# A graph-network tower: the coordinates' graph product from fp16 parts made on GpSimd, and two groups' sums joined

## The chip, the cores and the metric

The kernel runs on one core of a Trainium2 chip. The metric is the device time of one execution in microseconds (us); the time before is the median of three runs. The five engines are TensorE (matrix products; its weight loads are listed apart, as PEld), VectorE (DVE), ScalarE (ACT), GpSimd (POOL) and SyncE (SP, which here only issues transfers). Each works through its own instructions in order and waits on semaphores for the others.

## The reference

128 x 64 = 8192 frames of 75 nodes with 3 coordinates go through a tower of three graph layers, whose output is averaged over the nodes; then follow one attention block and one block of experts on the 8192 tokens.

```
def _layer(x, A, W, b, g, be, m, v, relu):
    x = jnp.einsum('btvc,co->btvo', x, W)
    x = jnp.einsum('uv,btvo->btuo', A, x)
    x = x + b
    x = (x - m) * (g * jax.lax.rsqrt(v + EPS)) + be
    if relu:
        x = jax.nn.relu(x)
    return x
...
x = _layer(x, A, W0, ..., relu=True)     # 3 -> 128
x = _layer(x, A, W1, ..., relu=True)     # 128 -> 128
x = _layer(x, A, W2, ..., relu=False)    # 128 -> 64
return x.mean(axis=2)
```

The change touches the tower alone, and of it the first layer's graph product (A times the raw coordinates) and the average of the second layer's output over the nodes.

## The kernel before, in words

The tower is a loop of 205 iterations of 40 frames. The first layer's graph product is made on the 3 raw coordinates, ahead of the layer's weights. An iteration therefore begins with one small product for the next iteration's 40 frames: `y_product`, fp32, the 75 x 120 coordinates `xcur` as weights and the 75 x 75 transposed matrix `at32` streamed. ScalarE takes the result's high fp16 part `yhi` (`y_high`), VectorE the remainder `ylo` (`y_low`), and SyncE writes both into the rows of `yt` with four transfers per half (`load_y`, L409). SyncE also loads the next `xcur` (L424) as soon as the product that read it is done.

The 40 frames are 8 groups of 5 frames, and each engine has a body of 8 steps `s`, one per group, written out by hand and shifted against each other:

- TensorE at step s: at s = 0 first `y_product` for the next iteration; then `l0` (first layer's weights, group s+3, reads `yt`, L1165), `a_product` (graph product of the second layer, group s+1, L1177), `w1_product` (second layer's weights, group s-1, L1193). At s = 5 `l0` begins with the next iteration's groups and waits for the first half of `yt`. `w1_product` waits for GpSimd's low part of its group.
- ScalarE: `h0_high` (high part of group s+3, L606), for the groups 0 and 3 (`AWAY`) also `h1_away` (L619), at s = 0 `y_high` (L601), and `p_copy` (two copies of group s+1 out of PSUM, L611).
- VectorE: `h0_low` (L873), then the sums over the nodes that `SUMS` lists for this step (`sum_h1`, L896), at s = 0 then `y_low` (L868), and for the groups other than 0 and 3 (`NEAR`) `weigh_h1` (L885).
- GpSimd: `p_low_part` of group s+1 (L478), and at s = 2 and s = 5 `weigh_away` for the groups 0 and 3 (L488).

`SUMS` maps a step to (iteration offset, groups): offset -1 sums groups of the iteration before. Four buffers (`PBUF`, `HBUF`) hold the parts of a group between its makers and readers. After the tower the attention and the experts follow, which the change leaves alone.

Of the kernel before, what the change touches and what calls it, by code (L numbers as in the profile page):

```python
# [29 lines left out]
F16 = mybir.dt.float16  # L30
BF16 = mybir.dt.bfloat16
U32 = mybir.dt.uint32
ALU = mybir.AluOpType
ACT = mybir.ActivationFunctionType
X = mybir.AxisListType.X
# [3 lines left out]
B, T, V, CIN = 128, 64, 75, 3  # L39
# [5 lines left out]
FRAMES = 5  # L45
# [5 lines left out]
STEP = 2 * HALF  # L51
ITERS = -(-TOKENS // STEP)
PADDED = ITERS * STEP
XCOLS = 2 * CIN * HALF
# [13 lines left out]
YTOP, HTOP, ATOP = 2.0 ** 8, 2.0 ** 14, 2.0 ** 14  # L68
PSCALE = 2.0 ** -15
AWAY = [0, 3]  # L70
NEAR = [s for s in range(GROUPS) if s not in AWAY]

SUMS = {1: [(-1, [6, 7])], 2: [(-1, [3])], 4: [(0, [1, 2])], 5: [(0, [0])], 7: [(0, [4, 5])]}
PBUF = 4
HBUF = 4
TINY = 2.0 ** -60
# [24 lines left out]
def build(nc, dram, out):  # L101
    ctx = ExitStack()
    with ctx:
        def sb(name, shape, dt=F32):
            return ctx.enter_context(nc.sbuf_tensor(name, shape, dt))

        def sem(name):
            return ctx.enter_context(nc.semaphore(name))

        bank = [ctx.enter_context(nc.psum_tensor(f"bank{n}", [P, 512], F32)) for n in range(8)]  # L110
# [3 lines left out]
        hbar = sb("hbar", [P, PADDED])  # L114
# [6 lines left out]
        at32 = sb("at32", [V, V])  # L121
# [20 lines left out]
        top = sb("top", [P, 5])  # L142
# [12 lines left out]
        ahi, alo = asplit[:, 0, :], asplit[:, 1, :]  # L155
# [23 lines left out]
        share = sb("share", [P, 1])  # L179

        xcur = sb("xcur", [V, XCOLS])
        yhi = sb("yhi", [XCOLS, V], F16)
        ylo = sb("ylo", [XCOLS, V], F16)
        yt = sb("yt", [YROWS, 2 * YPAD], F16)
# [6 lines left out]
        qaway = sb("qaway", [P, len(AWAY), GROUP])  # L191
        q = sb("q", [P, len(NEAR), GROUP])
# [85 lines left out]
        s_alone = sem("s_alone")  # L278

        xcur_in = sem("xcur_in")  # L280
        y_mm = sem("y_mm")
        y_hi_done = sem("y_hi_done")
        y_split = sem("y_split")
# [8 lines left out]
        q_done = sem("q_done")  # L292
        q_free = sem("q_free")
        away_h1 = sem("away_h1")
        away_q = sem("away_q")
        away_free = sem("away_free")
# [92 lines left out]
        def alone(eng, semaphore, value):  # L389


            eng.wait_ge(semaphore, value)
            eng.sem_inc(s_alone, 1)
# [1 line left out]

        names = ["g0", "beta0", "wsum", "absb", "yb", "pyb", "sx", "isx", "pra", "sa", "isa", "bound", "pb",
                 "t", "it", "wscale", "rs", "g1", "beta1", "nbeta1", "absum", "ipyb", "ipra", "ipb", "tmp",
                 "bm", "pbm", "wb", "pw", "k1", "z1", "p1", "s1", "isz", "p2", "s2", "gb", "pg", "sg", "isy", "sy", "pm", "km", "pn", "kn", "pgw", "kg", "kgi"]
        cols = {n: col[:, k:k + 1] for k, n in enumerate(names)}

        SMALL = [(ident, "ident"), (at32, "at"), (a32, "a"), (w0t, "w0t"), (bn0, "bn0"), (bn1, "bn1"), (w1, "w1")]
# [71 lines left out]
        def _(pool):  # L473
            pool.wait_ge(s_stat, 1)
            pool.partition_all_reduce(top[:, :], stat[:, :], P, bass.bass_isa.ReduceOp.max).then_inc(s_top, 1)
            def p_low_part(G, s):
                pool.wait_ge(p_copied, 2 * G + 2)
                pool.tensor_tensor(ptlo[:, s % PBUF, :], pt[:, s % PBUF, :], pthi[:, s % PBUF, :], ALU.subtract)\  # L478
                    .then_inc(p_low, 1)

            p_low_part(0, 0)

            def weigh_away(i, s):
                k = AWAY.index(s)
                pool.wait_ge(away_h1, i * len(AWAY) + k + 1)
                if not (isinstance(i, int) and i == 0):
                    pool.wait_ge(away_free, (i - 1) * len(AWAY) + k + 1)
                pool.tensor_tensor(qaway[:, k, :], h1away[:, :], abar[:, :, :].rearrange("p f u -> p (f u)"),  # L488
                                   ALU.mult).then_inc(away_q, 1)

            def body(i, first=False, last=False):
                for s in range(GROUPS):
                    if not (last and s + 1 >= GROUPS):
                        p_low_part(i * GROUPS + s + 1, s + 1)
                    if (s - 2) % GROUPS in AWAY and not (first and s < 2):
                        weigh_away(i if s >= 2 else i - 1, (s - 2) % GROUPS)

            body(0, first=True)
            with pool.Fori(1, ITERS - 1) as i:
                body(i)  # L500
            body(ITERS - 1, last=True)

            pool.wait_ge(s_wstat, 1)
# [94 lines left out]
        def _(act):  # L598
            def y_high(i):
                act.wait_ge(y_mm, i + 1)  # L600
                act.activation(yhi[:, :], bank[6][0:XCOLS, 0:V], ACT.Copy, scale=cols["sx"][0:XCOLS, :])\  # L601
                   .then_inc(y_hi_done, 1)

            def h0_high(G, s):
# [22 lines left out]
            act.activation(root[:, :], vareps[:, :], ACT.Sqrt).then_inc(s_root, 1)  # L627
            act.wait_ge(s_sx, 1)
            y_high(0)
            act.wait_ge(y_hi_done, 1)  # L630
            load_y(act, 0, high)
# [99 lines left out]
        def _(v):  # L731
            links = [0]

            def link(ins):
                links[0] += 1
                ins.then_inc(s_chain, 1)
                v.wait_ge(s_chain, links[0])

            c = cols
# [100 lines left out]
            v.wait_ge(s_w0t, 1)  # L840
            v.tensor_copy(w0x[:, :], bank[7][0:YFEATS, 0:C // 2].bitcast(F16)).then_inc(s_w0x, 1)
            link(v.tensor_scalar(c["isa"], c["pra"], 1.0 / ATOP, None, ALU.mult))
            link(v.tensor_tensor(c["rs"], c["it"], c["isa"], ALU.mult))

            link(v.scalar_tensor_tensor(c["bm"], top[:, 3:4], c["yb"], top[:, 4:5], ALU.mult, ALU.add))
# [19 lines left out]

            def y_low(i):
                v.wait_ge(y_hi_done, i + 1)
                v.scalar_tensor_tensor(ylo[:, :], bank[6][0:XCOLS, 0:V], c["sx"][0:XCOLS, :], yhi[:, :],  # L868
                                       ALU.mult, ALU.subtract).then_inc(y_split, 1)

            def h0_low(G, s):
                v.wait_ge(hi_done, G + 1)
                v.scalar_tensor_tensor(h0lo[:, s % HBUF, :], bank[s % 2][0:BLOCK, 0:BLOCKS * C], 0.0, h0hi[:, s % HBUF, :],  # L873
                                       ALU.max, ALU.subtract).then_inc(split_done, 1)
# [5 lines left out]
            def weigh_h1(i, s):  # L880

                v.wait_ge(w1_done, i * GROUPS + s + 1)
                if not (isinstance(i, int) and i == 0):
                    v.wait_ge(q_free, (i - 1) * len(NEAR) + NEAR.index(s) + 1)
                v.scalar_tensor_tensor(q[:, NEAR.index(s), :], bank[4 + s % 2][:, 0:GROUP], c["nbeta1"],  # L885
                                       abar[:, :, :].rearrange("p f u -> p (f u)"), ALU.max, ALU.mult)\
                 .then_inc(q_done, 1)

            def sum_h1(i, groups):
                n = len(groups)  # L890
                frames = hbar[:, bass.ds(i * STEP + groups[0] * FRAMES, n * FRAMES)]
                for mine, src, made, done in ((AWAY, qaway, away_q, away_free), (NEAR, q, q_done, q_free)):
                    if groups[0] in mine:
                        k = mine.index(groups[0])
                        v.wait_ge(made, i * len(mine) + k + n)
                        v.tensor_reduce(frames, src[:, k:k + n, :].rearrange("p g (f u) -> p (g f) u", u=V), X, ALU.add)\  # L896
                         .then_inc(done, n)

            def body(i, first=False, last=False):


                for s in range(GROUPS):
                    before = (i - 1, GROUPS - 1) if s == 0 else (i, s - 1)
                    if not (last and s + 3 >= GROUPS):
                        h0_low(i * GROUPS + s + 3, s + 3)
                    for offset, groups in SUMS.get(s, []):
                        if not (first and offset < 0):
# [10 lines left out]
            weigh_h1(ITERS - 1, GROUPS - 1)  # L918
            for step in SUMS:
                for offset, groups in SUMS[step]:  # L920
                    if offset < 0:
                        sum_h1(ITERS - 1, groups)
# [135 lines left out]
            n = [0]  # L1058
# [96 lines left out]
        @block.tensor  # L1155
        def _(pe):
            def y_product(i):
                pe.wait_ge(xcur_in, 16 * i + 16)
                pe.matmul(bank[6][0:XCOLS, 0:V], xcur[:, :], at32[:, :], start=True, stop=True).then_inc(y_mm, 1)  # L1159

            def l0(s):
                half, r = s % GROUPS // STACK, s % STACK
# [50 lines left out]
            def body(i, first=False, last=False):  # L1213
                for s in range(GROUPS):
                    G = i * GROUPS + s
                    if s == 0 and not last:
                        y_product(i + 1)
                    if not (last and s + 1 >= GROUPS):
                        pe.wait_ge(split_done, G + 2)
                    if s == 1:  # L1220
                        pe.wait_ge(yt_in[1], 64 * (i + 1))
                    if s == 5 and not last:
                        pe.wait_ge(yt_in[0], 64 * (i + 2))
                    if not (last and s + 3 >= GROUPS):
                        l0(s + 3)
                    if not (last and s + 1 >= GROUPS):
                        if not (first and s == 0):
                            pe.wait_ge(p_copied, 2 * G)
                        a_product(s + 1)
                    if not (first and s == 0):  # L1230
                        w1_product(*((i - 1, GROUPS - 1) if s == 0 else (i, s - 1)))
# [181 lines left out]
```

## Time and profile before

| | |
|---|---|
| median of 3 runs | 2835.41 us (2833.31 to 2838.62) |
| the profiled execution | 2837.59 us, span from first to last instruction 2835.8 us |
| busy share of the span | TensorE 93%, weight loads 76%, VectorE 94%, ScalarE 90%, GpSimd 70% |
| mean granted clock of TensorE | 0.974 of 2.4 GHz |
| the tower's loop | from about 70 us to about 2350 us of the span |

A trace shows for each instruction its start and its length; the lengths of successive instructions of one engine overlap, so what one costs its engine is the distance to the next start. "Idle before" is time in which an engine had nothing to do, with the work that ended it. Names are those of the program, with buffer numbers left out; `xs` is one large buffer that is used for many things in the later stages.

### The profile page before, as it was taken

To read this page: it belongs to the slowest core of one execution; us is meant where nothing else is said; L and a number is where in the kernel's file an instruction comes from. 1 tells how busy PE (TensorE), PEld (TensorE's weight loads), DVE (VectorE), ACT (ScalarE), POOL (GpSimd) and SP (SyncE) were. 2 spreads that over 40 slices of the span, in tenths; PEclk is the share of its full clock that TensorE was granted. 3 is DMA by queue.
4 is the path that set the end of the run, shared out by engine and by line. 5 is a ranking of instruction groups with operands and counts; after the bars stand their busy time and mean duration, and the time that the engine had idled before them with its cause. 6 is when DMAs were issued, how large, how long until landed. Compare 5 with 4: busy or idle time off the path is not lost.

```text
span 2835.8 us, 98367 instructions
## 1 busy us (share of the span) xinstructions
PE 2634.9 (93%) x29483; PEld 2141.3 (76%) x29483; DVE 2664.4 (94%) x5192; ACT 2563.5 (90%) x6133; POOL 1980.7 (70%) x2248
## 2 busy tenths in 40 slices
PE   0999999999999999999999999999999995867877
PEld 0888888888888888888888888888888884634444
DVE  7999999999999999999999999999999997669998
ACT  0999999999999999999999999999999993459998
POOL 0788788788887888878878888788887883522222
PEclk9999999999999999999999999999999996679999
DMA  6000000000000000000000000000000000000000
GB/s 143 10 10 10 10 10 10 10 10 10 10 9 10 10 10 10 10 10 10 10 10 10 10 10 9 10 10 10 10 10 10 10 9 1 0 1 7 7 7 8
DMA packets 150717, 34.59 MB, mean 12 GB/s; under 512 B 148299, under 2 KB 148811, under 8 KB 150567
## 3 DMA queue, kind: packets, MB, share of 16 engines
q1 hardware_dynamic: 149399, 33.69, 6.2%
q10 hardware_dynamic: 1296, 0.63, 0.1%
q8 instruction: 10, 0.16, 0.0%
q14 instruction: 12, 0.10, 0.0%
HBM read 9.87 MB, written 2.10 MB: 4 GB/s over the span
## 4 chain that ended last, share of the span: by engine, by line
PE 82%; issue 9%; POOL 4%; DVE 2%; SPq 1%; DMA 1%; ACT 1%; POOLq 0%; DVEq 0%; ACTq 0%
PE bank L1177 40%; PE bank L1193 28%; PE bank L1165 11%; POOL xs L572 2%; PE bank L1159 1%; DMA xcur<-xs 1%; PE bank L1252 1%; PE bank L1287 1%; PE bank L1259 0%; POOL xs L579 0%; SPq L420 0%; POOL xs L581 0%; POOL xs L514 0%; POOL xs L533 0%; SPq L446 0%
## 5 line engine op out<-in xcount | busy, mean ns | idle before, releaser
L478 POOL TENSOR_TENSOR ptlo<-pt,pthi 128x375 f16<-128x375 f32 x1640 | 1459.9, 902 | 473.4 <-ACT pthi L611 473.2
L1177 PE MATMUL bank<-ablk,h0hi 125*128 125x150 f16 (+1 forms) x9840 | 1294.1, 239 | 0.9 <-DVE h0lo L873 0.9
L1177 PE MATMUL bank<-ablk,h0lo 125*128 125x150 f16 (+1 forms) x4920 | 1129.3, 239 | 0.0
L873 DVE SCALAR_TENSOR_TENSOR h0lo<-bank,h0hi 125x384 f16<-125x384 f32 x1640 | 905.9, 552 | 69.4 <-ACT h0hi L606 12.8
L611 ACT ACTIVATE pt<-bank 128x375 f32<-128x375 f32 x1640 | 803.0, 490 | 76.1 <-PE bank L1177 3.4
L606 ACT ACTIVATE h0hi<-bank 125x384 f16<-125x384 f32 x1640 | 829.0, 506 | 16.4 <-PE bank L1165 16.4
L1177 PEld LDWEIGHTS bank<-ablk,h0hi 125*128 125x128 f16 x9840 | 838.8, 97 | 4.4 <-DVE h0lo L873 1.2
L611 ACT ACTIVATE pthi<-bank 128x375 f16<-128x375 f32 x1640 | 800.0, 488 | 0.0
L885 DVE SCALAR_TENSOR_TENSOR q<-bank,col,abar 128x375 f32<-128x375 f32 x1230 | 738.9, 601 | 1.1 <-PE bank L1193 0.9
L1165 PEld LDWEIGHTS bank<-w0b,yt 72*128 72x128 f16 x4920 | 400.4, 100 | 230.5 <-DMA yt<-ylo 66.8
L896 DVE TENSOR_REDUCE hbar<-q 128x750 f32 (+1 forms) x615 | 568.4, 924 | 0.2
L1165 PE MATMUL bank<-w0b,yt 72*128 72x128 f16 x4920 | 547.7, 219 | 12.0 <-DMA w0b<-w0x 11.7
L1193 PE MATMUL bank<-pthi,w1shi 128*128 128x375 f16 x1640 | 531.6, 324 | 1.3 <-POOL ptlo L478 1.3
L1193 PE MATMUL bank<-ptlo,w1shi 128*128 128x375 f16 x1640 | 528.9, 323 | 0.0
L1193 PE MATMUL bank<-pthi,w1slo 128*128 128x375 f16 x1640 | 527.8, 322 | 0.0
L1177 PEld LDWEIGHTS bank<-ablk,h0lo 125*128 125x128 f16 x4920 | 472.2, 96 | 2.9
L488 POOL TENSOR_TENSOR qaway<-h1away,abar 128x375 f32<-128x375 f32 x410 | 403.9, 985 | 0.0
L619 ACT ACTIVATE h1away<-bank,col 128x375 f32<-128x375 f32 x410 | 241.3, 588 | 0.0
L1193 PEld LDWEIGHTS bank<-ptlo,w1shi 128*128 128x128 f16 x1640 | 158.5, 97 | 104.1 <-issue 0.2
L1351 PEld LDWEIGHTS bank<-xs 128*128 128x128 f16 x3072 | 114.8, 98 | 139.9 <-DVE xs L1128 129.9
L896 DVE TENSOR_REDUCE hbar<-qaway 128x375 f32 (+1 forms) x410 | 218.9, 534 | 0.0
L572 POOL TENSOR_TENSOR xs<-xs 128x512 f32<-128x512 f32 x48 | 60.6, 1263 | 224.9 <-DVE xs L1138 224.9
(226 smaller groups left out, 2198.8 us busy)
## 6 DMA issues: line engine op xcount, KB each, us to landing
yt<-yhi SPq DMA_DIRECT2D x816, 8.8 KB
yt<-ylo SPq DMA_DIRECT2D x816, 8.8 KB
xs<-in_x SPq DMA_DIRECT2D x20, 360.4 KB, 19.1
xcur<-xs SPq DMA_DIRECT2D x205, 35.2 KB, 2.2
out<-xs SPq DMA_DIRECT2D x16, 128.0 KB, 2.0
ew<-in_ew SPq DMA_DIRECT2D x3, 512.0 KB
bn1row<-in_bn1t ACTq DMA_DIRECT2D x1, 320.0 KB, 4.6
bn2row<-in_bn2t ACTq DMA_DIRECT2D x1, 160.0 KB, 6.6
```

The lines of the kernel that those rows point to most:

```text
L478: pool.tensor_tensor(ptlo[:, s % PBUF, :], pt[:, s % PBUF, :], pthi[:, s % PBUF, :], ALU.subtract)\
L488: pool.tensor_tensor(qaway[:, k, :], h1away[:, :], abar[:, :, :].rearrange("p f u -> p (f u)"), ALU.mult).then_inc(away_q, 1)
L572: pool.tensor_tensor(part(0), part(0), part(k), ALU.add).then_inc(d_pool, 1)
L606: act.activation(h0hi[:, s % HBUF, :], bank[s % 2][0:BLOCK, 0:BLOCKS * C], ACT.Relu).then_inc(hi_done, 1)
L611: act.activation(dst[:, s % PBUF, :], bank[2 + s % 2][:, 0:GROUP], ACT.Copy, scale=PSCALE)\
L619: act.activation(h1away[:, :], bank[4 + s % 2][:, 0:GROUP], ACT.Relu, bias=cols["beta1"])\
L873: v.scalar_tensor_tensor(h0lo[:, s % HBUF, :], bank[s % 2][0:BLOCK, 0:BLOCKS * C], 0.0, h0hi[:, s % HBUF, :], ALU.max, ALU.subtract).then_ ...
L885: v.scalar_tensor_tensor(q[:, NEAR.index(s), :], bank[4 + s % 2][:, 0:GROUP], c["nbeta1"], abar[:, :, :].rearrange("p f u -> p (f u)"), AL ...
L896: v.tensor_reduce(frames, src[:, k:k + n, :].rearrange("p g (f u) -> p (g f) u", u=V), X, ALU.add)\
L1165: mm = pe.matmul(bank[s % 2][:, b * C:(b + 1) * C], yt[:, n:n + P], w0b[:, r * C:(r + 1) * C], start=True, stop=True, skip_group_check=True)
L1177: mm = pe.matmul(bank[2 + s % 2][:, c0:c0 + width], h[:, s % HBUF, b * C:(b + 1) * C], a[0:BLOCK, ABASE[b]:ABASE[b] + width], start=first, ...
L1193: mm = pe.matmul(bank[4 + s % 2][:, 0:GROUP], w[:, :], p[:, s % PBUF, :], start=(w is w1shi and p is pthi), stop=(p is ptlo))
```

## The change

In the tower's loop, `y_product` reads two fp16 parts of the coordinates and the two fp16 parts of the matrix that the second layer has anyway (`ahi`, `alo`): three fp16 products instead of one in fp32. The parts are made on GpSimd, for the iteration after the next: a scaling at step 3 (`x_scale`), the high part at step 4, the low part at step 6, each behind that step's `p_low_part`. `y_product` waits for the low part (`x_low`) instead of the transfer of `xcur`. The first product, ahead of the loop, stays in fp32. `y_high` and `y_low` use another scale (`sy2`), which VectorE works out in the set-up.

The second part: the sums of the groups 0 and 3, which stood at step 5 of their own iteration and at step 2 of the next as two operations, are one operation at step 0 of the next iteration. `weigh_away` then waits for the one sum of the iteration before.

```
-SUMS = {1: [(-1, [6, 7])], 2: [(-1, [3])], 4: [(0, [1, 2])], 5: [(0, [0])], 7: [(0, [4, 5])]}
+SUMS = {0: [(-1, AWAY)], 1: [(-1, [6, 7])], 4: [(0, [1, 2])], 7: [(0, [4, 5])]}
...
@@ GpSimd
+            def x_scale(n):
+                alone(pool, xcur_in, 16 * n + 16)
+                pool.tensor_scalar(xscaled[:, :], xcur[:, :], cols["xscale"][0:V, :], None, ALU.mult).then_inc(x_scaled, 1)
+
+            def x_high_part(n):
+                alone(pool, x_scaled, n)
+                pool.tensor_copy(xhi[:, :], xscaled[:, :]).then_inc(x_high, 1)
+
+            def x_low_part(n):
+                pool.wait_ge(x_high, n)
+                pool.tensor_tensor(xlo[:, :], xscaled[:, :], xhi[:, :], ALU.subtract).then_inc(x_low, 1)
+
+            pool.wait_ge(s_xscale, 1)
+            x_scale(1)
+            x_high_part(1)
+            x_low_part(1)
             p_low_part(0, 0)
...
-                    pool.wait_ge(away_free, (i - 1) * len(AWAY) + k + 1)
+                    pool.wait_ge(away_free, i * len(AWAY))
...
-            def body(i, first=False, last=False):
+            def body(i, first=False, last=False, closing=False):
                 for s in range(GROUPS):
                     if not (last and s + 1 >= GROUPS):
                         p_low_part(i * GROUPS + s + 1, s + 1)
+                    if not (last or closing):
+                        if s == 3:
+                            x_scale(i + 2)
+                        if s == 4:
+                            x_high_part(i + 2)
+                        if s == 6:
+                            x_low_part(i + 2)
                     if (s - 2) % GROUPS in AWAY and not (first and s < 2):
                         weigh_away(i if s >= 2 else i - 1, (s - 2) % GROUPS)
...
@@ VectorE, set-up
+            power_of_two(c["px"], top[:, 0:1])
+            link(v.reciprocal(c["xscale"], c["px"]))
+            link(v.tensor_scalar(c["xscale"], c["xscale"], HTOP, None, ALU.mult))
+            v.sem_inc(s_xscale, 1)
+            link(v.tensor_scalar(c["sy2"], c["px"], 1.0 / HTOP, c["isa"], ALU.mult, ALU.mult))
+            link(v.tensor_tensor(c["sy2"], c["sy2"], c["sx"], ALU.mult))
...
@@ VectorE, sum_h1
+                if groups is AWAY:
+                    v.wait_ge(away_q, i * n + n)
+                    span = hbar[:, bass.ds(i * STEP, (AWAY[1] + 1) * FRAMES)].rearrange("p (g f) -> p g f", f=FRAMES)
+                    v.tensor_reduce(span[:, AWAY[0]:AWAY[1] + 1:AWAY[1] - AWAY[0], :],
+                                    qaway[:, :, :].rearrange("p g (f u) -> p g f u", u=V), X, ALU.add).then_inc(away_free, n)
...
@@ TensorE
             def y_product(i):
-                pe.wait_ge(xcur_in, 16 * i + 16)
-                pe.matmul(bank[6][0:XCOLS, 0:V], xcur[:, :], at32[:, :], start=True, stop=True).then_inc(y_mm, 1)
+                if isinstance(i, int) and i == 0:
+                    pe.wait_ge(xcur_in, 16)
+                    mm = pe.matmul(bank[6][0:XCOLS, 0:V], xcur[:, :], at32[:, :], start=True, stop=True)
+                else:
+                    pe.wait_ge(x_low, i)
+                    for x, a in ((xhi, ahi), (xhi, alo), (xlo, ahi)):
+                        mm = pe.matmul(bank[6][0:XCOLS, 0:V], x[:, :], a, start=(x is xhi and a is ahi), stop=(x is xlo))
+                mm.then_inc(y_mm, 1)
```

## Rows read from the trace of the kernel before

**Rows 1.** Busy time by stretch: PE, PEld, DVE, ACT, POOL; granted clock, DMA share, GB/s.
```profile
1000.00:1500.00 500.00, 500.00 (x5494) 420.32 (x5493) 487.48 (x902) 483.97 (x1217) 401.33 (x452) 1.00 0.06 10
...
2600.00:2800.00 200.00, 159.36 (x2438) 88.72 (x2438) 183.34 (x269) 198.44 (x300) 56.44 (x54) 1.00 0.03 7
```

**Rows 2.** The graph product's line, 500 to 2000 us: ns min/median/max, first and last start.
```profile
L1159 PEld LDWEIGHTS bank<-at,xcur x270: 181/183/185, 504.5 to 1992.6; 75*120 75x120 f32 x135
```

**Rows 3.** TensorE's timeline in one iteration: start, length, engine, line, operation, count.
```profile
1004.33 0.33 PE L1159 MATMUL bank<-at,xcur 75*120 75x75 f32 x2
1004.50 0.33 PE L1165 MATMUL bank<-w0b,yt 72*128 72x128 f16 x3
...
1009.87 0.33 PE L1165 MATMUL bank<-w0b,yt 72*128 72x128 f16 x3
...
1011.30 0.34 PE L1165 MATMUL bank<-w0b,yt 72*128 72x128 f16 x3
...
1012.10 0.23 PE L1177 MATMUL bank<-ablk,h0lo 125*128 125x150 f16 x1
1012.26 0.33 PE L1193 MATMUL bank<-pthi,w1shi 128*128 128x375 f16 x1
```

**Rows 4.** Waits of 500 to 2000 us: total us, times, longest.
```profile
PEld bank L1165 <- DMA yt<-ylo: 44.5, 136, 0.3
```

**Rows 5.** GpSimd's timeline in the same iteration.
```profile
1004.19 1.76 POOL L478 TENSOR_TENSOR ptlo<-pt,pthi 128x375 f16<-128x375 f32 x2
...
1009.43 0.90 POOL L478 TENSOR_TENSOR ptlo<-pt,pthi 128x375 f16<-128x375 f32 x1 [0.69 <-ACT pthi L611]
1010.29 0.98 POOL L488 TENSOR_TENSOR qaway<-h1away,abar 128x375 f32<-128x375 f32 x1
1011.22 1.76 POOL L478 TENSOR_TENSOR ptlo<-pt,pthi 128x375 f16<-128x375 f32 x2
1013.52 0.90 POOL L478 TENSOR_TENSOR ptlo<-pt,pthi 128x375 f16<-128x375 f32 x1 [0.53 <-ACT pthi L611]
...
1015.32 0.91 POOL L478 TENSOR_TENSOR ptlo<-pt,pthi 128x375 f16<-128x375 f32 x1
```

**Rows 6.** Groups by line and shape, whole span: count, busy us, mean ns, idle before.
```profile
L478 POOL TENSOR_TENSOR ptlo<-pt,pthi 128x375 f16<-128x375 f32 x1640 | 1459.9, 902 | 473.4 <-ACT pthi L611 473.2
...
L546 POOL TENSOR_TENSOR xs<-xs 128x256 f16<-128x256 f32 x16 | 10.7, 671 | 8.4 <-ACT xs L705 8.4
...
L551 POOL COPY xs<-hbar 128x512 f32<-128x512 f32 x8 | 4.9, 628 | 0.0
...
L803 DVE TENSOR_SCALAR col<-col 128x1 uint32<-128x1 uint32 x11 | 1.7, 153 | 0.4
```

**Rows 7.** VectorE's timeline around the start of an iteration.
```profile
1004.51 0.92 DVE L896 TENSOR_REDUCE hbar<-q 128x750 f32 x1
1005.35 0.60 DVE L885 SCALAR_TENSOR_TENSOR q<-bank,col,abar 128x375 f32<-128x375 f32 x1
1005.86 0.55 DVE L873 SCALAR_TENSOR_TENSOR h0lo<-bank,h0hi 125x384 f16<-125x384 f32 x1
1006.33 0.28 DVE L868 SCALAR_TENSOR_TENSOR ylo<-bank,col,yhi 120x75 f16<-120x75 f32 x1
```

**Rows 8.** ScalarE's timeline in the same iteration.
```profile
1004.87 0.49 ACT L606 ACTIVATE h0hi<-bank 125x384 f16<-125x384 f32 x1
...
1011.73 0.50 ACT L606 ACTIVATE h0hi<-bank 125x384 f16<-125x384 f32 x1
...
1012.92 0.52 ACT L611 ACTIVATE pthi<-bank 128x375 f16<-128x375 f32 x1
```

**Rows 9.** SyncE's timeline: the transfers of the first half.
```profile
1006.73 1.59 SPq L409 DMA_DIRECT2D yt<-yhi  x2
1008.37 1.57 SPq L409 DMA_DIRECT2D yt<-ylo  x2
```

**Rows 10.** The chain that ended last, set-up: its last transfer (start, length).
```profile
64.62 1.85 DMA w0b<-w0x
```

More of the change, by code:

```diff
@@ L181, in build @@
         xcur = sb("xcur", [V, XCOLS])
+        xscaled = sb("xscaled", [V, XCOLS])
+        xhi = sb("xhi", [V, XCOLS], F16)
+        xlo = sb("xlo", [V, XCOLS], F16)
         yhi = sb("yhi", [XCOLS, V], F16)
@@ L280, in build @@
         xcur_in = sem("xcur_in")
+        s_xscale = sem("s_xscale")
+        x_scaled = sem("x_scaled")
+        x_high = sem("x_high")
+        x_low = sem("x_low")
         y_mm = sem("y_mm")
@@ L397, in build @@
                  "t", "it", "wscale", "rs", "g1", "beta1", "nbeta1", "absum", "ipyb", "ipra", "ipb", "tmp",
-                 "bm", "pbm", "wb", "pw", "k1", "z1", "p1", "s1", "isz", "p2", "s2", "gb", "pg", "sg", "isy", "sy", "pm", "km", "pn", "kn", "pgw", "kg", "kgi"]
+                 "bm", "pbm", "wb", "pw", "k1", "z1", "p1", "s1", "isz", "p2", "s2", "gb", "pg", "sg", "isy", "sy", "pm", "km", "pn", "kn", "pgw", "kg", "kgi", "px", "xscale", "sy2"]
         cols = {n: col[:, k:k + 1] for k, n in enumerate(names)}
@@ L498, in _ @@
             body(0, first=True)
-            with pool.Fori(1, ITERS - 1) as i:
+            with pool.Fori(1, ITERS - 2) as i:
                 body(i)
+            body(ITERS - 2, closing=True)
             body(ITERS - 1, last=True)
@@ L600, in y_high @@
                 act.wait_ge(y_mm, i + 1)
-                act.activation(yhi[:, :], bank[6][0:XCOLS, 0:V], ACT.Copy, scale=cols["sx"][0:XCOLS, :])\
+                unit = "sx" if isinstance(i, int) and i == 0 else "sy2"
+                act.activation(yhi[:, :], bank[6][0:XCOLS, 0:V], ACT.Copy, scale=cols[unit][0:XCOLS, :])\
                    .then_inc(y_hi_done, 1)
@@ L867, in y_low @@
                 v.wait_ge(y_hi_done, i + 1)
-                v.scalar_tensor_tensor(ylo[:, :], bank[6][0:XCOLS, 0:V], c["sx"][0:XCOLS, :], yhi[:, :],
+                v.scalar_tensor_tensor(ylo[:, :], bank[6][0:XCOLS, 0:V], c["sy2"][0:XCOLS, :], yhi[:, :],
                                        ALU.mult, ALU.subtract).then_inc(y_split, 1)
@@ L890, in sum_h1 @@
                 n = len(groups)
[L891 to L897, printed above, removed]
+                if groups is AWAY:
[4 more added lines that the diff above has]
+                else:
+                    k = NEAR.index(groups[0])
+                    v.wait_ge(q_done, i * len(NEAR) + k + n)
+                    v.tensor_reduce(hbar[:, bass.ds(i * STEP + groups[0] * FRAMES, n * FRAMES)],
+                                    q[:, k:k + n, :].rearrange("p g (f u) -> p (g f) u", u=V), X, ALU.add)\
+                     .then_inc(q_free, n)
             def body(i, first=False, last=False):
@@ L1157, in y_product @@
             def y_product(i):
-                pe.wait_ge(xcur_in, 16 * i + 16)
-                pe.matmul(bank[6][0:XCOLS, 0:V], xcur[:, :], at32[:, :], start=True, stop=True).then_inc(y_mm, 1)
+                if isinstance(i, int) and i == 0:
+                    pe.wait_ge(xcur_in, 16)
+                    mm = pe.matmul(bank[6][0:XCOLS, 0:V], xcur[:, :], at32[:, :], start=True, stop=True)
+                else:
+                    pe.wait_ge(x_low, i)
+                    for x, a in ((xhi, ahi), (xhi, alo), (xlo, ahi)):
+                        mm = pe.matmul(bank[6][0:XCOLS, 0:V], x[:, :], a, start=(x is xhi and a is ahi), stop=(x is xlo))
+                mm.then_inc(y_mm, 1)
             def l0(s):
```

## The prediction, on record before the changed kernel ran

> **What bounds the kernel now.** Start with the windows. In a steady stretch of the tower TensorE is busy all of 500 us at the full 2.4 GHz (granted clock 1.00); VectorE and ScalarE are busy 97%, GpSimd 80% [rows 1]. So TensorE sets the pace, and any wait put on it lengthens the run directly. The list of the graph product's own line gives the pace: its first and last start, 1488.1 us apart with the last pair's second load 0.16 after its first, hold 134 periods, so one iteration takes 11.10 us [rows 2].
>
> TensorE's timeline shows what is in it [rows 3]. I count from Y, the start of the graph product (1004.33). The product holds TensorE for 0.17 (to 1004.50). Then each of the eight steps takes (1009.87 - 1004.50) / 4 = 1.343. Twice TensorE is late: step 5 starts at 1011.30 where 1011.21 was possible, and the weight product of group 4 at 1012.26 where 1012.17 was (the product before it starts at 1012.10 and takes about 0.07). 0.17 + 8 x 1.343 + 0.18 = 11.09, which closes. The first lateness is the transfer of the split coordinates: the weight loads wait 0.33 for it each time, of which 0.09 reaches the products [rows 4]. The second is GpSimd: the low part of group 4 starts at 1011.22 and takes 0.90, and TensorE starts 0.14 after its end [rows 5]. Two chains beside TensorE have therefore no slack, and the change adds work to both.
>
> **Where the new GpSimd work stands.** GpSimd's order in an iteration, from its timeline [rows 5]: low part 3 at Y+5.10, weighing of group 0 at 5.96, low part 4 at 6.89, low part 5 right behind it, then an idle stretch until low part 6 at 9.19 (it waits for ScalarE's copy), weighing of group 3, low part 7 at 10.99, that is 0.12 before the next product starts at 11.10. The change puts the scaling behind low part 4, the high part behind low part 5, and the low part of x behind low part 7. TensorE asks for exactly this low part before the next graph product, at the head of step 0. Nothing else may pass it on TensorE: the whole next iteration is queued behind that wait. Even with no other change GpSimd would begin the new operation at 10.99 + 0.88 = 11.87, after TensorE wants to start. (Two low parts in a row take 1.76, so 0.88 each.)
>
> **Prices.** No row has these three operations; their size is 120 columns. Two-input operations writing fp16 take 671 ns for 256 columns and 902 for 375, 1.94 ns a column; a copy of 512 takes 628 [rows 6].
> - Low part of x (two inputs): along that line 671 - 136 x 1.94 = 407. Bounds: 290 (902 x 120/375) and 671 (the 256 row). I take 0.41.
> - Scaling and high part (one input): bounds 0.15 (628 x 120/512) and 0.41. I take 0.30 and 0.25, between the copy and the two-input line. They fill an idle stretch: GpSimd reaches low part 6 at 6.89 + 0.88 + 0.30 + 0.88 + 0.25 = 9.20, where the copy is awaited until 9.19 anyway. Without that cover they would cost their 0.55.
> - Graph product: three fp16 products of 75 columns for two fp32 ones. Below: three first-layer products of 128 columns take the 0.17 between 1004.50 and the next line's start, so 75 columns 0.10. Above: each fp32 pair of load and product takes 0.085 in the trace, three 0.26. I take 0.14, nearer to the fp16 row: 0.03 saved.
>
> The Trainium skill (TensorE: Matmul & The Clock Gate, on weight-path modes and fast weight load) says the fast load is on only for full 128-column weights that aren't fp32; these weights have 120 columns. With that page's estimate of columns / 1.2 ns for a load, three would take 0.30, and by it the sum below would be 0.16 longer a period, an estimate of some 3212 us; no row here has a 120-column fp16 load.
>
> **The second edit.** The sums of the groups 0 and 3 stood at steps 5 and 2 of VectorE, as two operations of 375; now one of 750 stands at step 0 ahead of the low part of y. VectorE saves a little in total, which buys nothing since TensorE is not waiting for its total. But the low part of y is what the coordinate transfer waits for. On VectorE's timeline [rows 7] an h0 low part takes 0.47 to the next start, a sum of 750 0.84, and y's low part starts at Y+2.00, late because the weighing of group 6 holds VectorE until 1.53. With TensorE held at Y by GpSimd that weighing is done earlier, so the h0 low part follows ScalarE's high part (starts 0.54, takes 0.49 [rows 8]) at 1.07; then the sum at 1.54; then y's low part at 2.38. That is 0.38 later than now. SyncE then issues four transfers of about 0.79 each, from 1006.73 on [rows 9], and nothing shortens those. Step 5 can therefore start at 6.97 + 0.38 = 7.35 instead of 6.97, where TensorE would be ready at 0.14 + 5 x 1.343 = 6.86: a wait of 0.49 instead of 0.09. Behind step 5's first product stand ScalarE's high part of group 8 (Y+7.40, 0.09 behind the product's end) and the copies of group 6 (their second at 8.59) [rows 8]; all move by 0.38, and so does GpSimd's low part 6, to 9.57.
>
> **The sum.** Low part 6 at 9.57; from there to low part 7 takes 1.80 (1013.52 to 1015.32); low part 7 takes 0.88; x's low part 0.41; hand-over 0.14: the next graph product starts at 9.57 + 1.80 + 0.88 + 0.41 + 0.14 = 12.80. TensorE would have been there at 7.35 + 3 x 1.343 = 11.38, so it stands idle 1.42 in each iteration. The old wait of 0.09 for group 4's low part goes, since step 5 is later. The other orders hold: VectorE's h0 low part 4 ends near 3.6 and is wanted at 4.2.
>
> The period grows by 12.80 - 11.10 = 1.70. The first wait with nothing ahead of it is for the second fp16 product; 203 periods lie between the 204 fp16 products, so 203 x 1.70 = 345. The set-up gets six small VectorE operations of about 0.15 [rows 6]: above 1.2 with their hand-overs, below nothing, because its end is a transfer that landed at 66.5 [rows 10]; I take nothing. The start, the last iteration and the later stages keep their times.
>
> The profiled execution took 2837.6 (span 2835.8 and 1.8 around it), 2.2 over the median. 2837.6 + 345 - 2.2 = 3180.
>
> **Rivals.**
> 1. Only GpSimd's chain grows (15%). If y's low part is not later, low part 6 stays at 9.19 and the period is 12.42: 203 x 1.32 = 268, 3103 us. For it: the 0.38 is the difference of two chains on VectorE. Against it: the transfer has no slack today.
> 2. The fp16 product saves nothing (10%): its weight loads pace it at the 0.26 of three fp32 pairs. All behind Y moves by 0.12: 203 x 0.12 = 24, 3204 us. For it: the load of a product cannot begin under a running product while TensorE stands at the wait. Beside it stands the skill's rule named above.
> 3. The other side: faster (3%). Were x's low part ready when TensorE comes, the product shortened by up to 0.07 and both 0.09 waits gone with VectorE's relief, the period would be 10.85: 203 x -0.25 = -51, 2785 us. It decides at Y+11.0: GpSimd would have to start low part 7 by about 9.6, not 10.99. Its low part 6 alone waits for ScalarE until 9.19, so the trace speaks against it.
> 4. The clock (4%): if the idle 1.42 a period made TensorE drop to 1.2 GHz, each step would take nearly twice as long and the time could pass 3500. Against it: in the last stage TensorE is busy 80% of 200 us at granted clock 1.00 [rows 1]; here (12.80 - 1.42 - 0.49) / 12.80 = 85%.
>
> **How the numbers follow.** My forecast has 68%: 3180, its own range 3140 to 3215 by the bounds of x's low part. Cheapest: rival 1 with 0.29 for the low part and 0.10 for the product, 12.42 - 0.12 - 0.04 = 12.26, 235 us more, 3070. Dearest of the sum: 0.67 and 0.26, 12.80 + 0.26 + 0.12 = 13.18, 422 more, 3257. The range of 3080 to 3240 leaves out the ends of these and the rivals 3 and 4. Slower by over 0.2%, about what a measurement here can tell from no change, holds everything but rival 3: 0.96; faster 0.03; no change 0.01, a cancelling for which I see no mechanism.
>
> **What will show it.** In the profile of the changed kernel: TensorE's weight loads of the graph product wait for GpSimd's low part of x, 203 times, 1.2 to 1.6 us each, the longest wait of the page; the wait for y's transfer grows from 0.33 to about 0.7; the graph product starts every 12.8 us; TensorE's busy share in the tower falls to about 85%, at clock 1.00; GpSimd's low part of x takes 0.3 to 0.5. If that operation is waited for but shorter than 0.2 or longer than 0.7, a price is wrong. If the wait for the transfer does not grow, rival 1 holds. If TensorE does not wait for GpSimd at all, the reading of the order is wrong and with it the whole forecast.

## The result: 11% slower, and the profile after

The changed kernel takes 3149.59 us (median of 4 runs, 3147.09 to 3150.91) against 2834.36 of the kernel before in the same runs: a ratio of 1.1108, 95% interval 1.1089 to 1.1127. The prediction had 3180, in a range of 3080 to 3240, and slower. The profiled execution has a span of 3145.3 us at a mean clock of 0.976.

Line numbers have moved: L485 is GpSimd's low part of a group, L511 its weighing, L490, L494 and L498 the scaling, high part and low part of x; L1206 is the graph product, L1213 the first layer; L638 is ScalarE's high part and L643 its copy; L911 is VectorE's h0 low part, L932 the joined sum, L906 y's low part. In the runs further down the numbers move again; there the names of the tiles tell which operation it is. The waits of the whole span (total us, times, longest), against [rows 4]:

```profile
PEld bank L1206 <- POOL xlo L498: 295.3, 203, 1.6
...
PEld bank L1213 <- DMA yt<-ylo: 140.0, 203, 1.0
```

Two waits of the weight loads, each once in every one of 203 periods: on average 1.45 us for the low part of x, which did not exist before, and 0.69 for the transfer, which was 0.33. TensorE's timeline shows the same period as [rows 3], from one graph product to the next:

```profile
1004.69 0.30 PE L1206 MATMUL bank<-asplit,xhi 75*120 75x75 f16 x2 [1.07 <-POOL xlo L498]
1004.82 0.22 PE L1206 MATMUL bank<-asplit,xlo 75*120 75x75 f16 x1
1004.88 0.34 PE L1213 MATMUL bank<-w0b,yt 72*128 72x128 f16 x3
...
1010.25 0.33 PE L1213 MATMUL bank<-w0b,yt 72*128 72x128 f16 x3
1012.05 0.34 PE L1213 MATMUL bank<-w0b,yt 72*128 72x128 f16 x3 [0.30 <-DMA yt<-ylo]
...
1014.74 0.33 PE L1213 MATMUL bank<-w0b,yt 72*128 72x128 f16 x3
1017.32 0.30 PE L1206 MATMUL bank<-asplit,xhi 75*120 75x75 f16 x2 [1.07 <-POOL xlo L498]
```

With Y = 1004.69 the next product starts at Y+12.63. The product holds TensorE for 0.19. Step 5 starts at 7.36, where 0.19 + 5 x 1.343 = 6.90 was possible: 0.46 lost. TensorE is ready for the next product at 1014.74 + 1.343 = 1016.08 and starts at 1017.32: 1.24 lost. The list of this line gives the mean: first and last start 1478.8 us apart for 118 products, 117 periods, so 12.64. 203 x (12.64 - 11.10) = 313 of the 315.2 us measured.

GpSimd's timeline of this period answers to [rows 5]:

```profile
1009.81 0.90 POOL L485 TENSOR_TENSOR ptlo<-pt,pthi 128x375 f16<-128x375 f32 x1 [0.69 <-ACT pthi L643]
1010.66 0.98 POOL L511 TENSOR_TENSOR qaway<-h1away,abar 128x375 f32<-128x375 f32 x1
1011.60 0.91 POOL L485 TENSOR_TENSOR ptlo<-pt,pthi 128x375 f16<-128x375 f32 x1
1012.48 0.59 POOL L490 TENSOR_SCALAR xscaled<-xcur,col 75x120 f32<-75x120 f32 x1
1013.03 0.91 POOL L485 TENSOR_TENSOR ptlo<-pt,pthi 128x375 f16<-128x375 f32 x1
1013.88 0.29 POOL L494 CAST xhi<-xscaled 75x120 f16<-75x120 f32 x1
1014.21 0.89 POOL L485 TENSOR_TENSOR ptlo<-pt,pthi 128x375 f16<-128x375 f32 x1
1015.06 0.98 POOL L511 TENSOR_TENSOR qaway<-h1away,abar 128x375 f32<-128x375 f32 x1
1016.00 0.89 POOL L485 TENSOR_TENSOR ptlo<-pt,pthi 128x375 f16<-128x375 f32 x1
1016.86 0.40 POOL L498 TENSOR_TENSOR xlo<-xscaled,xhi 75x120 f16<-75x120 f32 x1
```

From low part 3 on GpSimd is never idle for more than 0.04: its order alone carries the chain to x's low part, and 0.06 behind that TensorE starts. But ScalarE's copy for low part 6 (the row at 1014.21) ends at about the same moment as the high part of x, 1014.13 against 1014.17:

```profile
1013.63 0.50 ACT L643 ACTIVATE pthi<-bank 128x375 f16<-128x375 f32 x1
```

That copy stands behind step 5 in ScalarE's order, and step 5 waits for the transfer, which VectorE's low part of y sets off. VectorE's rows answer to [rows 7]:

```profile
1005.77 0.56 DVE L911 SCALAR_TENSOR_TENSOR h0lo<-bank,h0hi 125x384 f16<-125x384 f32 x1 [0.70 <-ACT h0hi L638]
1006.25 0.92 DVE L932 TENSOR_REDUCE hbar<-qaway 128x750 f32 x1
1007.09 0.29 DVE L906 SCALAR_TENSOR_TENSOR ylo<-bank,col,yhi 120x75 f16<-120x75 f32 x1
```

The h0 low part starts at Y+1.08, the sum at 1.56, y's low part at 2.40 (before: 2.00).

So the trace alone leaves a question open: two chains, GpSimd's own order and the late transfer, meet at low part 6. Which of them costs what?

### The profile page after: what moved, and what is told of

It reads as the page before. It is cut to its first block, busy times and chain, and to the rows that moved or that the text cites. A ratio compares the mean times of both kernels' runs of the same rounds, so it can differ in the third digit from the quotient of the medians.

```text
span 3145.3 us, 99383 instructions
## 1 busy us (share of the span) xinstructions
PE 2663.9 (85%) x29687; PEld 2116.1 (67%) x29687; DVE 2708.8 (86%) x4993; ACT 2603.6 (83%) x6133; POOL 2216.0 (70%) x2860
## 4 chain that ended last, share of the span: by engine, by line
issue 46%; POOL 44%; POOLq 3%; DVE 2%; PE 2%; SPq 1%; DMA 1%; ACT 1%; DVEq 0%; ACTq 0%
POOL ptlo L485 29%; POOL qaway L511 5%; POOL xscaled L490 4%; POOL xs L603 2%; POOL xhi L494 2%; POOLq L484 2%; POOL xlo L498 1%; DMA xcur<-xs 1%; PE bank L1300 1%; POOLq L508 0%; PE bank L1307 0%; POOL xs L610 0%; SPq L427 0%; POOL xs L612 0%; PE bank L1335 0%
## 5 line engine op out<-in xcount | busy, mean ns | idle before, releaser
L485 POOL TENSOR_TENSOR ptlo<-pt,pthi 128x375 f16<-128x375 f32 x1640 | 1473.2, 898 | 531.5 <-ACT pthi L643 520.5
L911 DVE SCALAR_TENSOR_TENSOR h0lo<-bank,h0hi 125x384 f16<-125x384 f32 x1640 | 910.6, 555 | 295.3 <-ACT h0hi L638 250.7
L638 ACT ACTIVATE h0hi<-bank 125x384 f16<-125x384 f32 x1640 | 825.1, 503 | 293.5 <-PE bank L1213 293.5
L643 ACT ACTIVATE pt<-bank 128x375 f32<-128x375 f32 x1640 | 797.5, 486 | 67.7 <-PE bank L1225 3.0
L643 ACT ACTIVATE pthi<-bank 128x375 f16<-128x375 f32 x1640 | 797.4, 486 | 0.0
L1213 PE MATMUL bank<-w0b,yt 72*128 72x128 f16 x4920 | 548.8, 220 | 73.0 <-DMA yt<-ylo 62.9
L1213 PEld LDWEIGHTS bank<-w0b,yt 72*128 72x128 f16 x4920 | 390.9, 99 | 302.4 <-DMA yt<-ylo 140.0
L511 POOL TENSOR_TENSOR qaway<-h1away,abar 128x375 f32<-128x375 f32 x410 | 401.9, 980 | 0.0
L1206 PE MATMUL bank<-asplit,xhi 75*120 75x75 f16 x408 | 61.4, 235 | 218.1 <-POOL xlo L498 218.1
L1206 PEld LDWEIGHTS bank<-asplit,xhi 75*120 75x120 f16 x408 | 37.8, 131 | 295.3 <-POOL xlo L498 295.3
```

What stands on the lines that cost most here:

```text
L638: act.activation(h0hi[:, s % HBUF, :], bank[s % 2][0:BLOCK, 0:BLOCKS * C], ACT.Relu).then_inc(hi_done, 1)
L643: act.activation(dst[:, s % PBUF, :], bank[2 + s % 2][:, 0:GROUP], ACT.Copy, scale=PSCALE)\
L1213: mm = pe.matmul(bank[s % 2][:, b * C:(b + 1) * C], yt[:, n:n + P], w0b[:, r * C:(r + 1) * C], start=True, stop=True, skip_group_check=True)
```

## The experiments

Ratios are to the kernel before in the same runs, with 95% intervals. "Theory A" is each time the reading held when that experiment was set up; its text says what it is. The kernel before took 2834 us in the runs of the changed kernel and 2837 to 2839 in those of the experiments, so a difference in us between the two sets is uncertain by about 4; the ratios take this out.

**The fp16 parts without the joined sum.**

```
-SUMS = {0: [(-1, AWAY)], 1: [(-1, [6, 7])], 4: [(0, [1, 2])], 7: [(0, [4, 5])]}
+SUMS = {1: [(-1, [6, 7])], 2: [(-1, [3])], 4: [(0, [1, 2])], 5: [(0, [0])], 7: [(0, [4, 5])]}
...
-                    pool.wait_ge(away_free, i * len(AWAY))
+                    pool.wait_ge(away_free, (i - 1) * len(AWAY) + k + 1)
```

> The fp16 parts and the fp16 graph product as in the change, the sums of groups 0 and 3 as before. Theory A (two chains arrive together at GpSimd's low part 6: ScalarE's copy at Y+9.52 and GpSimd's own scaling and high part at Y+9.5, so taking one away changes nothing): period 12.6, 3145 us, within 8 us of the changed kernel. Theory B (as predicted: the coordinate transfer, late by the joined sum, sets low part 6): low part 6 at 9.21, period 12.32, some 63 us under the changed kernel, 3087. Under both, TensorE's wait for the transfer at step 5 is gone.

3135.09 us, ratio 1.1043 (1.1025 to 1.1061). The transfer wait is gone from the list of waits, and with it 14.5 us (18 by the ratios): more than the 8 of theory A, far from the 63 of theory B. The wait for x's low part takes a part of what was freed:

```profile
PEld bank L1202 <- POOL xlo L498: 186.2, 119, 1.6
```

1.56 each, against 1.45. Of the 0.46 that TensorE lost at step 5 it now loses 0.28 ahead of the weight products of groups 4 and 5 in that step and the next (1009.12 where 1008.92 was possible, 1010.55 where 1010.47 was), since GpSimd's low parts for them start no earlier (Y+6.93 and 8.36, in the changed kernel 6.91 and 8.34). What sets low part 6 now is GpSimd's own order alone. In the period that starts at Y = 1001.16 ScalarE's copy ends at Y+9.13, and low part 6 (the last of these rows, the first is the graph product) still starts only at Y+9.46, right behind the high part of x:

```profile
1001.16 0.30 PE L1202 MATMUL bank<-asplit,xhi 75*120 75x75 f16 x2 [1.19 <-POOL xlo L498]
...
1009.77 0.52 ACT L643 ACTIVATE pthi<-bank 128x375 f16<-128x375 f32 x1
...
1010.37 0.28 POOL L494 CAST xhi<-xscaled 75x120 f16<-75x120 f32 x1
1010.62 0.89 POOL L485 TENSOR_TENSOR ptlo<-pt,pthi 128x375 f16<-128x375 f32 x1
```

That is 0.06 earlier than in the changed kernel, 203 x 0.06 = 12 us.

**The change without the scaling.**

```
-            def x_scale(n): ...
...
             def x_high_part(n):
-                alone(pool, x_scaled, n)
-                pool.tensor_copy(xhi[:, :], xscaled[:, :]).then_inc(x_high, 1)
+                alone(pool, xcur_in, 16 * n + 16)
+                pool.tensor_copy(xhi[:, :], xcur[:, :]).then_inc(x_high, 1)
...
-                        if s == 3:
-                            x_scale(i + 2)
...
```

> The changed kernel without its scaling on GpSimd: the fp16 parts are made from the unscaled coordinates, at the same steps 4 and 6, and the scale of the result is changed to match, so the same product is computed. It takes 0.55 us off GpSimd in each period, ahead of low part 6. Theory A: no change, 3145 to 3150 us, since ScalarE's copy still arrives at 9.5; GpSimd idles there instead. Theory B': GpSimd's work alone sets the period: 0.5 less a period, 100 us less, 3045.

3151.28 us, ratio 1.1105 (1.1086 to 1.1123): 0.55 us less work for GpSimd in each period, and nothing won. It idles in front of low part 6 instead:

```profile
1002.38 0.29 POOL L490 CAST xhi<-xcur 75x120 f16<-75x120 f32 x1
1003.30 0.90 POOL L485 TENSOR_TENSOR ptlo<-pt,pthi 128x375 f16<-128x375 f32 x1 [0.63 <-ACT pthi L636]
```

**Both taken away**, the two edits above in one kernel.

> Both taken away: no scaling on GpSimd and the sums as before. Theory A: now low part 6 starts at 9.21 and the period is 9.21 + 1.79 + 0.86 + 0.40 + 0.06 = 12.32: 3087 us, though each of the two alone gives nothing. Rival: the two are independent, and the sum of their two single effects comes out.

3084.8 us, ratio 1.0869 (1.0851 to 1.0887): 65 us under the change (68 by the ratios), where the two alone gave 14 (18) and none. The two chains really are parallel. Low part 6 starts at 1004.15, and the period's Y is the next product's 1007.26 less one period of 12.32: at Y+9.21, as theory A had it:

```profile
1004.15 0.90 POOL L485 TENSOR_TENSOR ptlo<-pt,pthi 128x375 f16<-128x375 f32 x1 [0.30 <-ACT pthi L636]
...
1007.26 0.30 PE L1191 MATMUL bank<-asplit,xhi 75*120 75x75 f16 x2 [1.03 <-POOL xlo L494]
```

What remains is 246 us over the kernel before. By the reading it is the place of x's low part behind low part 7, and the runs that move it test this.

**The joined sum alone**, with the fp32 product. The edit is the change's second part by itself.

```
-SUMS = {1: [(-1, [6, 7])], 2: [(-1, [3])], 4: [(0, [1, 2])], 5: [(0, [0])], 7: [(0, [4, 5])]}
+SUMS = {0: [(-1, AWAY)], 1: [(-1, [6, 7])], 4: [(0, [1, 2])], 7: [(0, [4, 5])]}
```

> The joined sum at step 0 alone, with the fp32 graph product. Theory A: TensorE no longer stands still ahead of the product, so VectorE has not caught up, and y's low part is late by the whole 0.84 of the sum: the first-layer product of step 5 starts at Y+7.81, the period is 7.81 + 3 x 1.343 = 11.84, 203 x 0.74 = 150 us more, 2985 us. Rival B: late by 0.38 only, as in the changed kernel: period 11.40, 2895 us. Rival C: hidden, 2834.

2993.09 us, ratio 1.0547 (1.0529 to 1.0564). TensorE's timeline:

```profile
1006.08 0.34 PE L1163 MATMUL bank<-at,xcur 75*120 75x75 f32 x2
...
1013.91 0.34 PE L1169 MATMUL bank<-w0b,yt 72*128 72x128 f16 x3 [0.79 <-DMA yt<-ylo]
...
1025.79 0.34 PE L1169 MATMUL bank<-w0b,yt 72*128 72x128 f16 x3 [0.80 <-DMA yt<-ylo]
```

Step 5 at Y+7.83 and a period of 11.88, where theory A had 7.81 and 11.84. Y's low part starts at Y+2.84, 0.84 later than the 2.00 of before:

```profile
1008.92 0.29 DVE L868 SCALAR_TENSOR_TENSOR ylo<-bank,col,yhi 120x75 f16<-120x75 f32 x1
```

An edit that saves VectorE a little work costs 5.5% by its place, 154 us. In the full change it is worth only the 14.5 us by which the run without it was quicker: the rest hides behind the stall for x's low part.

**The three operations moved** to steps where GpSimd idled, the joined sum left at step 0.

```
-                        if s == 3:
+                        if s == 0:
                             x_scale(i + 2)
-                        if s == 4:
+                        if s == 1:
                             x_high_part(i + 2)
-                        if s == 6:
+                        if s == 4:
                             x_low_part(i + 2)
```

> The changed kernel with GpSimd's scaling, high part and low part of x moved from steps 3, 4 and 6 to steps 0, 1 and 4, where GpSimd idled before the change; the joined sum stays at step 0. Theory A (order, not work: nothing of the three then stands between ScalarE's copies and the product): no wait of TensorE for the low part of x; what is left is the transfer wait of the joined sum alone, period 11.9, 2990 us. Rival: GpSimd's added 1.2 us of work cost wherever they stand, period 12.2 or more, over 3050 us.

2992.29 us, ratio 1.0548 (1.0532 to 1.0564): the same as the joined sum alone. The wait for x's low part is gone from the list of waits though GpSimd does the same work.

**Moved, and the sums as before.**

> As the run with the early parts, and the sums of groups 0 and 3 back at steps 5 and 2: only the fp16 product and its three operations are left, none waited for. Theory A: no wait at all, and the fp16 product takes what its weight loads allow, 0.19 against 0.17 for fp32: period 11.12, 2834 to 2842 us, the same as before. Rival: its loads hide under the product before it and it takes 0.10 to 0.13: period 11.05, 2823 to 2830 us, faster by 0.2 to 0.4%. A second rival: GpSimd's added work still costs, over 2850.

2830.63 us, ratio 0.9977 (0.9968 to 0.9986). The product:

```profile
1011.80 0.26 PE L1202 MATMUL bank<-asplit,xhi 75*120 75x75 f16 x2
1011.88 0.22 PE L1202 MATMUL bank<-asplit,xlo 75*120 75x75 f16 x1
1011.94 0.34 PE L1209 MATMUL bank<-w0b,yt 72*128 72x128 f16 x3
```

0.14 (1011.80 to 1011.94), so theory A was wrong on this point, and the rival's 0.10 to 0.13 was nearly it. The first loads show what differs from the 0.19 of the changed kernel, there first and then here:

```profile
1017.32 0.18 PEld L1206 LDWEIGHTS bank<-asplit,xhi 75*120 75x120 f16 x2 [1.45 <-POOL xlo L498]
```
```profile
1011.64 0.29 PEld L1202 LDWEIGHTS bank<-asplit,xhi 75*120 75x120 f16 x2
```

In the changed kernel the load waits and begins with the product (1017.32); here it begins 0.16 ahead of it. The time agrees: 203 x 0.03 = 6 of the 7.4 us won. This is the whole worth of the fp16 product in that form.

**Moved, and the joined sum at step 2**, behind y's low part.

```
-SUMS = {0: [(-1, AWAY)], 1: [(-1, [6, 7])], 4: [(0, [1, 2])], 7: [(0, [4, 5])]}
+SUMS = {1: [(-1, [6, 7])], 2: [(-1, AWAY)], 4: [(0, [1, 2])], 7: [(0, [4, 5])]}
```

> Early parts, and the joined sum moved from step 0 to step 2, behind y's low part. Theory A: y's low part is no longer behind the sum, the transfer wait returns to 0.09, and the time is that of the run with the early parts and the old sums, within 6 us: joining costs nothing there. Rival: any sum of 750 between steps 7 and 2 makes VectorE late for TensorE: over 2850 us.

2832.16 us, ratio 0.998 (0.9971 to 0.9989), within 2 us of the run before. Joining is free there, and wins nothing either: VectorE's total was not what TensorE waited for.

**Moved, old sums, and the parts padded to 128 columns.**

```
-        xhi = sb("xhi", [V, XCOLS], F16)
-        xlo = sb("xlo", [V, XCOLS], F16)
+        xhi = sb("xhi", [V, P], F16)
+        xlo = sb("xlo", [V, P], F16)
...
-                        mm = pe.matmul(bank[6][0:XCOLS, 0:V], x[:, :], a, ...)
+                        mm = pe.matmul(bank[6][:, 0:V], x[:, :], a, ...)
```

> As the run with the early parts and the old sums, with the fp16 parts padded from 120 to 128 columns (eight columns of zeros, rows of the result that nothing reads). Theory A (the weight loads of 120 columns pace the three fp16 products at 0.065 each, and 128 columns load faster, 97 against 131 ns as the first-layer loads do): 0.05 to 0.08 less a period, 10 to 16 us under that run. Rival: the products are paced by their columns or by something else: no difference.

2824.9 us, ratio 0.9959 (0.9945 to 0.9972). The loads' own lines, 120 columns (in the run "Moved, and the sums as before") and then 128 (this one), ns min/median/max, and the product with 128:

```profile
L1202 PEld LDWEIGHTS bank<-asplit,xhi x272: 132/134/135, 502.5 to 1997.0; 75*120 75x120 f16 x136
```
```profile
L1204 PEld LDWEIGHTS bank<-asplit,xhi x272: 96/98/100, 500.7 to 1990.2; 75*128 75x128 f16 x136
```
```profile
1008.32 0.24 PE L1204 MATMUL bank<-asplit,xhi 75*128 75x75 f16 x2
1008.39 0.20 PE L1204 MATMUL bank<-asplit,xlo 75*128 75x75 f16 x1
1008.42 0.33 PE L1211 MATMUL bank<-w0b,yt 72*128 72x128 f16 x3
```

More columns load in less time, and the product shrinks from 0.14 to 0.10. 5.7 us are won over the run with 120 columns (203 x 0.04 = 8 by these rows) instead of the 10 to 16 expected, which had been counted from 0.19. The Trainium skill (TensorE: Matmul & The Clock Gate, on fast weight load) says the fast load is on only for full 128-column weights that aren't fp32. These two runs agree: 132 to 135 ns at 120 columns, 96 to 100 at 128.

**Y's low part first**, in the kernel before.

```
                     before = (i - 1, GROUPS - 1) if s == 0 else (i, s - 1)
+                    if s == 0 and not last:
+                        y_low(i + 1)
                     if not (last and s + 3 >= GROUPS):
                         h0_low(i * GROUPS + s + 3, s + 3)
```

> The kernel before with one line moved: at step 0 VectorE makes y's low part ahead of the h0 low part instead of behind it, so the coordinate transfer starts some 0.47 us earlier and the 0.09 wait for it at step 5 goes. Theory A: nothing is won, within 5 us, since the weight product of group 4 in the same step waits for GpSimd's low part, whose time does not move: that wait grows from 0.09 to 0.18. Rival: the waits are independent and 203 x 0.09 = 18 us are won, 2818.

2836.72 us, ratio 0.9996 (0.9987 to 1.0005): nothing. Step 5, and the weight product of group 4 in it:

```profile
1005.08 0.33 PE L1159 MATMUL bank<-at,xcur 75*120 75x75 f32 x2
...
1011.96 0.33 PE L1165 MATMUL bank<-w0b,yt 72*128 72x128 f16 x3
...
1012.75 0.23 PE L1177 MATMUL bank<-ablk,h0lo 125*128 125x150 f16 x1
1013.01 0.33 PE L1193 MATMUL bank<-pthi,w1shi 128*128 128x375 f16 x1
```

Step 5 starts at Y+6.88 without a wait (before: 6.97), and the weight product at Y+7.93 as before: it waits 0.19 instead of 0.09. The first wait of this step is worth nothing while the second, whose end stands still, follows it. The other way round, the second made shorter and the first left, was not tried.

**The quickest form of the product**: padded, without scaling, the parts at steps 0 and 1, old sums, y's low part first. It leaves out the scaling, so the parts no longer adapt to the size of the coordinates as they do in the change. Of the edit, what the runs above do not show:

```
...
+                        if s == 0:
+                            x_high_part(i + 2)
+                        if s == 1:
+                            x_low_part(i + 2)
...
```

> What the runs point to as the quickest form of the fp16 product: parts padded to 128 columns, made without scaling at steps 0 and 1 of GpSimd, the sums as before, and y's low part first at step 0. Theory A: as the padded run with early parts, 2821 to 2828 us, 0.4% under before: the product's 0.07 a period is all there is to win. Rival: with the transfer wait gone as well 18 us more, 2807.

2824.09 us, ratio 0.9952 (0.9938 to 0.9965), the lowest of all and 13 us under the kernel before. It can't be told from the padded run (2824.9): y's low part first and the missing scaling add nothing that shows.

## Why the prediction was right, and where its steps were off

- **What bounds and what is queued where**: right. TensorE set the pace, and the low part of x stood where the order put it, behind low part 7. Waits at the foretold places, 203 of each, 1.45 (foretold 1.2 to 1.6) and 0.69 (about 0.7). The early parts show it from the other side: same work, no wait.
- **The sum's path, term by term** (foretold, measured): low part 6 at 9.57, 9.52; to low part 7 1.80, 1.79; to x's low part 0.88, 0.86; that 0.41, 0.40; hand-over 0.14, 0.06. Together 12.80 and 12.63: 203 x 0.17 = 35 us, where the forecast was 30 us too high. The hand-over (from the end of GpSimd's operation to TensorE's start) is the largest miss: the 0.14 was taken from a weight product that waited for GpSimd, and the graph product started after 0.06. Why the two differ, no run shows.
- **The price of the scaling**: wrong, and outside its bounds. "Bounds 0.15 and 0.41 ... I take 0.30"; the group's mean is 587 ns for 120 columns, more than the two-input operation of that size (407). The high part (285 ns, foretold 0.25) and x's low part (407, foretold 407) fitted. The three groups of the changed kernel, 500 to 2000 us (count, busy us, mean ns, idle before):

```profile
L490 POOL TENSOR_SCALAR xscaled<-xcur,col 75x120 f32<-75x120 f32 x119 | 69.9, 587 | 0.0
L498 POOL TENSOR_TENSOR xlo<-xscaled,xhi 75x120 f16<-75x120 f32 x118 | 48.1, 407 | 0.0
L494 POOL CAST xhi<-xscaled 75x120 f16<-75x120 f32 x119 | 34.0, 285 | 0.0
```

- **What sets low part 6**: half wrong. The prediction had GpSimd arrive at 9.20 and wait for ScalarE's copy until 9.57. With the true price both arrive at 9.5: the copy ends at 9.44, the high part of x at 9.48. That the forecast did not suffer is luck: the scaling's 0.25 too little just filled the gap that the late copy left, and much more would have moved low part 6. Rival 1 did suffer: it took 3103 us for the case that the transfer is not late, and that run took 3135, because GpSimd's own order then decides. Only with the scaling gone too does 3085 come out.
- **The joined sum**: right within 0.02. Y's low part was foretold at 2.38 (2.40) and step 5 at 7.35 (7.36), and the argument that VectorE catches up during the stall was tested by taking the stall away: then the full 0.84 shows.
- **The product**: 0.14 was taken, and 0.19 came, between the bounds of 0.10 and 0.26, so rival 2 was partly at work. The loads, which no longer hide, make the product 0.05 longer than where they do (0.14); 203 x 0.05 = 10 us is an estimate of their cost, if all behind the product moves with it, and no run measures it in this kernel. By the estimate of the Trainium skill (TensorE: Matmul & The Clock Gate, on weight loads) of columns / 1.2 ns for a load, which the prediction quotes, the three loads would have taken 0.30. The trace does not agree: the rows list 131 to 135 ns for each load, more than its 100, but the loads overlap, and the product took 0.19.
- **TensorE's busy share**: foretold at about 85%, 89% in the tower, since the listed lengths of products run on into the waits: counted by starts TensorE loses 1.24 and 0.46 a period, listed as idle are 1.07 and 0.30. The clock stayed at 1.00, as foretold:

```profile
1000.00:1500.00 500.00, 445.05 (x4866) 364.64 (x4864) 436.22 (x751) 432.85 (x1068) 398.23 (x516) 1.00 0.05 9
```

- **Its own range**: "3140 to 3215 by the bounds of x's low part" does not follow from its figures. From 0.29 to 0.67 for that operation instead of 0.41 the time goes from 3156 to 3233. The measured 3149.6 lies under that, since the hand-over and other terms of the sum came out smaller.

The added VectorE operations of the set-up were not tried by themselves; all that the periods leave unexplained of the 315 us is about 2.

## What to carry to other kernels

The three operations added to an engine with idle time cost nothing at one place in its order and about 300 us at another (old sums, 2830.63 against 3135.09): ask which instruction a new one is queued behind, when that one ends, and who asks for the result first. Before pricing the removal of a wait, look for the second chain that ends at the same instruction: taking away one of the two chains here gave 14 us or none, both together 65. The first of two waits in one step was worth nothing here as long as the later one's end stood still. A product this small (0.17 of 11.10 us) bounds its own gain, so look first at the price of feeding it.

## What was not expected of the hardware

- On GpSimd a multiplication of 75 x 120 fp32 by one value per partition took 587 ns, a subtraction of two such operands to fp16 407, a conversion to fp16 285.
- Weight loads of 120 fp16 columns took 131 to 135 ns, of 128 columns 96 to 100. Three products of 75 columns held TensorE for 0.14 us with the first and 0.10 us with the second, and for 0.19 us (120 columns) when the first load had to wait for its data.
